# Dummy matmuls, the order of the denominators, the transposes and the down weights in a two-layer attention and FFN kernel

## The chip, the cores and the metric

One Trainium2 chip, eight cores, one program. Each core computes one batch entry alone, and nothing passes between cores. The metric is the device time of the slowest core in microseconds: 46.17 us, the median of 3 runs (46.16 to 46.3).

## The reference

```python
x = x + L0_xattn(layernorm(x), ctx)        # 16 heads of 8, softmax over 120 context rows, Wo, bo
x = x + L0_ffn(layernorm(x))               # 2 shared experts + top 4 of 16 routed ones, gelu, softmax gate
x = x + L1_xattn(layernorm(x), ctx, mask)  # one head of 128, masked softmax; Wq, Wk, Wv, Wo with biases
x = x + L1_ffn(layernorm(x))               # q, k, v each from a 16-leaf decision-tree FFN (depth 4), then
                                           # softmax(q k / sqrt(128)) v
```

x is 128 tokens by 128 features per core, the context 120 by 128, all in float32.

## The kernel before

There are no loops over tiles: 128 tokens lie on 128 partitions, and the whole program is one pass over four stages, written out by hand for each engine with semaphores. Each engine runs its list in order; `wait_ge` holds the engine and all that is behind it. TensorE writes eight PSUM banks, which are used again and again under several names.

Start. ScalarE and SyncE load x and the context (L293, L200), then SyncE the weights. TensorE runs five dummies of zeros, 128x512 (L517, the helper `warm`), while x is on its way. Then come FOLD (L525), the transpose of the centred x (L529, input x0b from L390, read as x0T by L300), the spread of rstd0 (L531; rstd0 is GpSimd's power of ve0, L388 and L247, the spread is copied by L302), the queries (L534) and qT0 (L398).

First attention. `scores(p)` for four groups (L539), `scoresT_of` (L544); VectorE takes negative maxima (L378). `less_max(p)` (L551) adds them to the transposed scores, ScalarE takes exponential p (L306), and `denominators(p)` and `values(p)` (both L558, through `attend`) sum it; both wait on s_p for exponential p. The last denominators lead to the reciprocal (L405), onT (L408), the product with the centred weights (L615) and the new stream x1c (L412). WOC (L595) is read as woc by ScalarE (L309), later CVO (L610, L311).

Between the stages the context products of the second attention are made (L612 to L626): kT1 and vT1, then aK, cB and vo. The stream is transposed (L623, read as x1cT, L318); its logits (L629) go through top (L416) and lshift (L419) on VectorE, and x1nT (L374) follows on the same engine. The expert products are `moe_up` (L640), with the gate's transpose (L651) behind the third group, gelu (L329), gating (L439) and `moe_down` (L655). The down weights are centred by GpSimd (L260, L262) from a sum by VectorE (L403). GpSimd then does rstd1, the masks and the value step.

Second attention and tree FFN follow, with dummies in the waits (from L666). In the tail `ffn_down` (L729) adds chunks of two matmuls each. Between them stand the scores of q and k (L756; k is VectorE's kT, L500) and the transpose of the exponential (L760, read by L359); behind the last chunk v is copied (L506), and L764 uses both.

## Time and profile before

| | before |
|---|---|
| median of 3 runs | 46.17 us |
| profiled execution, its own time | 45.68 us |
| span of its slowest core (core 3) | 43.9 us |
| spans of the eight cores | 41.6 to 43.9 us |
| TensorE busy | 38.2 us, 323 matmuls |
| VectorE, ScalarE, GpSimd busy | 22.7, 18.3, 16.3 us |

A span runs from the first to the last instruction of a core; what lies around it is 1.8 us in this execution. Times in the rows are microseconds from the start of that core's span. PE is TensorE's matmul, PEld its weight load, DVE VectorE, ACT ScalarE, POOL GpSimd. The number behind x counts instructions merged into one row; the duration is then from the first's start to the last's end. In brackets stands how long the engine sat idle before, and what ended that.

### The profile page before, as it was taken

Reading aid. Unit: us, or ns where it says so; the run is one execution under the profiler, and the core shown is the slowest. Engines: PE = TensorE matmul, PEld = TensorE weight load, DVE = VectorE, ACT = ScalarE, POOL = GpSimd, SP = SyncE. Lnnn points to the kernel's source line nnn. Section 1 sums busy time; section 2 is a strip of 40 time slices with the busy share of each in tenths; the row PEclk is TensorE's granted clock in tenths of the full one; section 3 lists DMA queues with packets and bytes.
Section 4 is the critical chain, followed back from the end, with each engine's and each line's share of the span. In section 5 each row is a group of like instructions: output and inputs, shape, how many; then the busy total and the mean of one; then the engine's idle time right before and its main releaser. Section 6 shows DMA issues by size and latency. Waiting matters only on the chain.

```text
span 43.9 us, 888 instructions; the slowest of 8 cores (41.6 to 43.9 us)
## 1 busy us (share of the span) xinstructions
PE 38.2 (87%) x323; PEld 29.0 (66%) x323; DVE 22.7 (52%) x60; ACT 18.3 (42%) x52; POOL 16.3 (37%) x43
## 2 busy tenths in 40 slices
PE   1998969999999997699999799999999999999400
PEld 1216643779778793699954152877999999995200
DVE  0025220599706453948971585256999993231310
ACT  0859600004890555899972321103892702006000
POOL 4997056000199018892005001900199580000000
PEclk9999999999999999999999999999999999999999
DMA  0123996999999999999810000000000000000001
GB/s 0 47 82 34 209 240 181 234 278 311 274 305 314 280 314 295 336 314 336 336 56 0 0 0 0 15 7 0 0 0 0 0 0 0 0 0 0 0 4 56
DMA packets 1503, 5.33 MB, mean 121 GB/s; under 512 B 175, under 2 KB 860, under 8 KB 1244
## 3 DMA queue, kind: packets, MB, share of 16 engines
q1 hardware_dynamic: 1356, 5.21, 40.7%
q10 hardware_dynamic: 144, 0.08, 0.6%
q8 instruction: 2, 0.03, 0.3%
q14 instruction: 1, 0.01, 0.1%
HBM read 5.22 MB, written 0.07 MB: 121 GB/s over the span
## 4 chain that ended last, share of the span: by engine, by line
PE 79%; DVE 6%; DMA 5%; issue 3%; ACT 2%; DVEq 0%
PE bank L729 13%; PE bank L714 11%; PE bank L640 5%; DMA xw<-in_x 5%; PE bank L558 5%; PE bank L655 5%; PE bank L539 5%; PE bank L517 4%; PE bank L544 4%; PE bank L551 3%; PE bank L690 2%; PE bank L534 2%; PE bank L525 2%; PE bank L595 1%; PE bank L764 1%
## 5 line engine op out<-in xcount | busy, mean ns | idle before, releaser
L517 PE MATMUL bank<-zero 128*128 128x512 f16 x19 | 6.3, 446 | 1.0 <-DVE zero L382 1.0
L289 POOL TENSOR_TENSOR hid<-biased,taken 128x512 f32<-128x512 f32 x3 | 3.9, 1284 | 3.8 <-ACT biased L347 3.7
L714 PE MATMUL bank<-x3nT,w_sb 128*128 128x128 f32 x40 | 5.2, 281 | 0.0
L347 ACT ACTIVATE biased<-bank,pc 128x128 f32<-128x128 f32 x12 | 3.4, 370 | 3.9 <-PE bank L714 3.9
L219 POOL TENSOR_TENSOR rstd<-ve,minushalf 128x1 f32<-128x1 f32 x3 | 1.7, 569 | 8.6 <-DVE ve L366 8.6
L714 PEld LDWEIGHTS bank<-x3nT,w_sb 128*128 128x128 f32 x40 | 4.7, 192 | 0.3 <-issue 0.2
L306 ACT ACTIVATE probT<-bank 120x512 f32<-120x512 f32 x4 | 2.3, 597 | 5.4 <-PE bank L551 5.3
L729 PE MATMUL bank<-hid,w_sb 128*128 128x128 f32 x32 | 3.7, 275 | 0.0
L729 PEld LDWEIGHTS bank<-hid,w_sb 128*128 128x128 f32 x32 | 3.7, 192 | 0.0
L491 DVE SCALAR_TENSOR_TENSOR hid<-biased,taken 128x512 f32<-128x512 f32 x3 | 3.5, 1166 | 0.1
L517 PEld LDWEIGHTS bank<-zero 128*128 128x128 f16 x19 | 2.1, 117 | 2.1 <-DVE zero L382 1.0
L378 DVE TENSOR_REDUCE negmax<-bank 128x4 bf16<-128x480 f32 x4 | 2.4, 650 | 2.1 <-PE bank L539 2.1
L640 PE MATMUL bank<-x1nT,up_sb 128*128 128x128 f32 x18 | 2.4, 279 | 0.7 <-DVE x1nT L374 0.7
L640 PEld LDWEIGHTS bank<-x1nT,up_sb 128*128 128x128 f32 x18 | 2.2, 194 | 0.9 <-issue 0.9
L544 PEld LDWEIGHTS bank<-qT,keys_by 32*120 32x120 f32 x32 | 2.0, 318 | 0.9 <-issue 0.9
L539 PE MATMUL bank<-keys_by,qT 32*128 32x480 f32 x8 | 2.0, 1083 | 0.4 <-DVE qT L398 0.4
L729 PE MATMUL bank<-w_sb,hid 128*128 128x128 f32 x16 | 2.3, 275 | 0.0
L262 POOL TENSOR_TENSOR downc<-down_sb,downc 128x1152 f32<-128x1152 f32 x1 | 2.1, 2130 | 0.1
L729 PEld LDWEIGHTS bank<-w_sb,hid 128*128 128x128 f32 x16 | 2.0, 191 | 0.0
L655 PE MATMUL bank<-downc,gated 128*128 128x129 f32 x16 | 2.0, 276 | 0.0
L260 POOL TENSOR_SCALAR downc<-dsum 128x9 f32<-128x9 f32 x1 | 0.3, 273 | 4.5 <-DVE dsum L403 4.5
L544 PE MATMUL bank<-qT,keys_by 32*120 32x128 f32 x32 | 1.9, 416 | 0.0
(177 smaller groups left out, 74.6 us busy)
## 6 DMA issues: line engine op xcount, KB each, us to landing
w_sb<-in_w SPq DMA_DIRECT2D x2, 1536.0 KB, 15.0
down_sb<-in_down SPq DMA_DIRECT2D x1, 576.0 KB, 6.0
up_sb<-in_up SPq DMA_DIRECT2D x1, 576.0 KB, 8.8
pc<-in_packc SPq DMA_DIRECT2D x1, 318.0 KB, 7.1
pv<-in_packv SPq DMA_DIRECT2D x1, 192.0 KB, 2.9
leafb_sb<-in_leafb SPq DMA_DIRECT2D x1, 192.0 KB, 9.3
xw<-in_x ACTq DMA_DIRECT2D x1, 74.0 KB, 2.2
ctxT_sb<-in_ctxT SPq DMA_DIRECT2D x1, 64.0 KB, 2.0
```

Source lines behind the costliest of these rows:

```text
L289: pool.tensor_tensor(hid[:, 4 * g:4 * g + 4, :], biased[:, 4 * g:4 * g + 4, :], taken_of(g), ALU.mult).then_inc(s_hp, 1)
L306: act.activation(probT[:, p, :], SCT[p][0:S2, :], ACT.Exp, scale=SCALE).then_inc(s_p, 1)
L347: last = act.activation(biased[:, k, :], FUP[g % 4][:, k % 4 * T:(k % 4 + 1) * T], ACT.Relu, bias=pc[:, C_B1 + k:C_B1 + k + 1])
L378: dve.tensor_reduce(negmax[:, p, :], SC[p][:, 0:GROUPS * S2].rearrange("t (j k) -> t j k", k=S2), AX.X, ALU.max, negate=True).then_inc(s_n ...
L491: dve.scalar_tensor_tensor(hid[:, 4 * g:4 * g + 4, :], biased[:, 4 * g:4 * g + 4, :], 0.0, taken_of(g), ALU.max, ALU.mult).then_inc(s_hv, 1)
L517: pe.matmul(where[:, :], zero[:, :].broadcast_to([128, 128]), zero[:, :].broadcast_to([128, 512]), start=True, stop=True)
L539: pe.matmul(SC[p][:, 0:GROUPS * S2], qT0[32 * p:32 * p + 32, :], keys_by[32 * p:32 * p + 32, :, :].rearrange("d j k -> d (j k)"), start=Tr ...
L544: pe.matmul(SCT[p][0:S2, j * T:(j + 1) * T], keys_by[32 * p:32 * p + 32, j, :], qT0[32 * p:32 * p + 32, :], start=(j == 0), stop=False, ti ...
L640: last = pe.matmul(UP[i][:, (c - c0) * T:(c - c0 + 1) * T], up0_sb[:, c * 128:(c + 1) * 128], src[:, :], start=True, stop=True)
L655: return pe.matmul(Y1[:, 0:DM], src[:, c, :], downc[:, c, :], start=first, stop=last)
L714: last = pe.matmul(FUP[g % 4][:, i * T:(i + 1) * T], w1_sb[:, c * 128:(c + 1) * 128], xnT[3][:, :], start=True, stop=True)
L729: return pe.matmul(FACC[net][:, 0:128], *((w, act) if net < 2 else (act, w)), start=start, stop=stop)
```

## The change

- TensorE: `warm` gets a width. One dummy of 256 columns stands behind the five, one of 128 behind L525, one of 256 behind L529, one of 384 behind L534.
- VectorE: x0b ahead of ve0. woc is read by VectorE behind the negative maxima, in place of ScalarE.
- TensorE: denominators 0, less_max 2, denominators 1, less_max 3, values 0, values 1 in this order. The banks of OT and DEN are swapped.
- TensorE: the transpose of the stream ahead of the second context product; the vo product behind the spread of rstd1, in another bank, with a wait for aK and cB. ScalarE: x1cT ahead of aK and cB; vo behind the gelus; x2cT ahead of lpart1. GpSimd: its steps in the order of these. TensorE waits for vo ahead of the dummies behind `moe_down`.
- GpSimd: the down weights in two instructions, chunks 0 to 5 ahead of rstd1 and 6 to 8 behind it. TensorE waits for both.
- Tail: two chunks between the fourth group and L756 in place of three, two behind L760 in place of one.

```diff
--- before.py
+++ after.py
@@ -182,7 +182,7 @@
         FOLD, X0T_P, RB0, QT0_P = bank[0], bank[1], bank[2], bank[3]
         SC, SCT = bank[4:8], bank[0:4]
         WOC_P, CVO_P = bank[4][:, 256:256 + DM], bank[0][:, 0:DM]
-        OT, DEN, CTXW, Y0, CTXP, VO = bank[5], bank[6], bank[4], bank[1], bank[7], bank[3]
+        OT, DEN, CTXW, Y0, CTXP = bank[6], bank[5], bank[4], bank[1], bank[7]
         XT1, LOG, RB1, UP, GATE, Y1 = bank[1], bank[2], bank[6], (bank[5], bank[4], bank[1], bank[2], bank[3]), bank[6], bank[0]
         XT2, S1, P1T_P, MIX1 = bank[1], bank[2], bank[3], bank[4]
         XT3, RB3, NODE = bank[5], bank[6], bank[7]
@@ -259,22 +259,25 @@
             pool.wait_ge(s_dsum, 1)
             pool.tensor_scalar(downc[:, :, D:DM], dsum[:, :, None], 1.0 / D, None, ALU.mult).then_inc(s_dmean, 1)
             pool.wait_ge(s_dmean, 1)
-            pool.tensor_tensor(downc[:, :, 0:D], down0_sb[:, :, :], downc[:, :, D:DM].broadcast_to([128, CHUNKS0, D]), ALU.subtract
-                               ).then_inc(s_downc, 1)
-
+            def centre_down(c0, c1):
+                pool.tensor_tensor(downc[:, c0:c1, 0:D], down0_sb[:, c0:c1, :], downc[:, c0:c1, D:DM].broadcast_to([128, c1 - c0, D]),
+                                   ALU.subtract).then_inc(s_downc, 1)
+
+            centre_down(0, 6)
             pool.wait_ge(s_pc, 16)
             rstd_of(1)
+            centre_down(6, CHUNKS0)
             pool.tensor_scalar(mscale[:, :], mask_sb[:, :], SCALE, None, ALU.mult).then_inc(s_mk, 1)
             pool.tensor_scalar(mneg[:, :], mask_sb[:, :], -NEG, NEG, ALU.mult, ALU.add).then_inc(s_mk, 1)
 
-            pool.wait_ge(s_cpr, 3)
+            pool.wait_ge(s_cpr, 4)
             pool.wait_ge(s_mk, 2)
             pool.tensor_tensor(aKm[:, :], aK[:, :], mscale[:, :], ALU.mult).then_inc(s_mk, 1)
-            pool.wait_ge(s_cpr, 5)
             pool.tensor_tensor(cmask0[:, :], cB[:, :], mscale[:, :], ALU.mult).then_inc(s_mk, 1)
-            pool.tensor_scalar(vom[:, D:DM], vosum[:, :], 1.0 / D, None, ALU.mult).then_inc(s_vom, 1)
             pool.wait_ge(s_mk, 4)
             pool.tensor_tensor(cmask[:, :], cmask0[:, :], mneg[:, :], ALU.add).then_inc(s_mk, 1)
+            pool.wait_ge(s_cpr, 5)
+            pool.tensor_scalar(vom[:, D:DM], vosum[:, :], 1.0 / D, None, ALU.mult).then_inc(s_vom, 1)
             pool.wait_ge(s_vom, 1)
             pool.tensor_scalar(vom[:, 0:D], vo[:, :], vom[:, D:DM], None, ALU.subtract).then_inc(s_vom, 1)
             rstd_of(2)
@@ -305,20 +308,16 @@
                 act.wait_ge(s_sT, p + 1)
                 act.activation(probT[:, p, :], SCT[p][0:S2, :], ACT.Exp, scale=SCALE).then_inc(s_p, 1)
 
-            act.wait_ge(s_wocp, 1)
-            act.activation(woc[:, :], WOC_P[:, :], ACT.Copy).then_inc(s_woc, 1)
             act.wait_ge(s_cvop, 1)
             act.activation(cvoc[:, :], CVO_P[:, :], ACT.Copy).then_inc(s_cvoc, 1)
             for i, dst, kw in ((0, kT1, {"bias": pc[:, C_BK:C_BK + 1]}), (1, vT1, {"bias": pc[:, C_BV:C_BV + 1]})):
                 act.wait_ge(s_cp, 2)
                 act.activation(dst[:, :], CTXW[:, i * 128:i * 128 + S2], ACT.Identity, **kw).then_inc(s_cpr, 1)
+            act.wait_ge(s_xcTp, 1)
+            act.activation(xcT[1][:, :], XT1[:, 0:T], ACT.Copy).then_inc(s_xcT, 1)
             act.wait_ge(s_cp, 4)
             act.activation(aK[:, :], CTXP[:, 0:S2], ACT.Copy).then_inc(s_cpr, 1)
-            act.wait_ge(s_xcTp, 1)
-            act.activation(xcT[1][:, :], XT1[:, 0:T], ACT.Copy).then_inc(s_xcT, 1)
             act.activation(cB[:, :], CTXP[:, 128:128 + S2], ACT.Copy).then_inc(s_cpr, 1)
-            act.wait_ge(s_cp, 5)
-            act.activation(vo[:, :], VO[0:S2, 0:D], ACT.Copy, accum_out=vosum[:, :]).then_inc(s_cpr, 1)
             act.wait_ge(s_lsh, 1)
             act.activation(lexp[:, :], lshift[:, :], ACT.Exp).then_inc(s_lexp, 1)
 
@@ -328,11 +327,13 @@
                 act.wait_ge(s_up, i + 1)
                 act.activation(gelu[:, c0:c1, :].rearrange("p c t -> p (c t)"), UP[i][:, 0:(c1 - c0) * T], ACT.Gelu).then_inc(s_ge, 1)
 
+            act.wait_ge(s_cp, 5)
+            act.activation(vo[:, :], CTXP[0:S2, 256:256 + D], ACT.Copy, accum_out=vosum[:, :]).then_inc(s_cpr, 1)
             act.activation(tiny[:, 2:3], tiny[:, 0:1], ACT.Exp)
+            act.wait_ge(s_xcTp, 2)
+            act.activation(xcT[2][:, :], XT2[:, 0:T], ACT.Copy).then_inc(s_xcT, 1)
             act.wait_ge(s_leaf, 2)
             act.activation(lpart[1][:, :, :], lres[:, :, :], ACT.Copy).then_inc(s_leaf, 1)
-            act.wait_ge(s_xcTp, 2)
-            act.activation(xcT[2][:, :], XT2[:, 0:T], ACT.Copy).then_inc(s_xcT, 1)
             act.wait_ge(s_ax, 1)
             act.activation(p1[:, :], s1[:, :], ACT.Exp, bias=s1max[:, :]).then_inc(s_ae, 1)
             act.wait_ge(s_apT, 1)
@@ -385,9 +386,9 @@
             dve.wait_ge(s_ln0, 1)
             dve.bn_aggr(mv[:, :], stats[:, :]).then_inc(s_ln0, 1)
             dve.wait_ge(s_ln0, 2)
+
+            dve.tensor_scalar(x0b[:, 0:D], x_sb[:, :], mv[:, 0:1], None, ALU.subtract).then_inc(s_x0c, 1)
             dve.tensor_scalar(ve0[:, :], mv[:, 1:2], EPS, None, ALU.add).then_inc(s_ln0, 1)
-
-            dve.tensor_scalar(x0b[:, 0:D], x_sb[:, :], mv[:, 0:1], None, ALU.subtract).then_inc(s_x0c, 1)
             dve.wait_ge(s_same, 3)
             dve.wait_ge(s_fold, 1)
             dve.tensor_tensor(wqk[:, :].rearrange("d (p j e) -> d j p e", p=PER, e=HD),
@@ -399,6 +400,8 @@
             for p in range(PER):
                 negative_max(p)
 
+            dve.wait_ge(s_wocp, 1)
+            dve.tensor_copy(woc[:, :], WOC_P[:, :]).then_inc(s_woc, 1)
             dve.wait_ge(s_down0, 16)
             dve.tensor_reduce(dsum[:, :], down0_sb[:, :, :], AX.X, ALU.add).then_inc(s_dsum, 1)
             dve.wait_ge(s_den, 1)
@@ -511,27 +514,31 @@
 
         @block.tensor
         def _(pe):
-            def warm(count, where=bank[7]):
+            def warm(count, where=bank[7], width=512):
 
                 for _ in range(count):
-                    pe.matmul(where[:, :], zero[:, :].broadcast_to([128, 128]), zero[:, :].broadcast_to([128, 512]), start=True,
+                    pe.matmul(where[:, 0:width], zero[:, :].broadcast_to([128, 128]), zero[:, :].broadcast_to([128, width]), start=True,
                               stop=True)
 
             pe.wait_ge(s_zero, 1)
             warm(5)
+            warm(1, width=256)
 
             pe.wait_ge(s_x, 16)
             pe.wait_ge(s_wqt, 1)
             pe.matmul(FOLD[:, 0:D], wqt[:, :, :].rearrange("k h e -> k (h e)"),
                       xw[:, None, X_WK:X_WK + HD].broadcast_to([128, HEADS, HD]), start=True, stop=True).then_inc(s_fold, 1)
+            warm(1, width=128)
             pe.wait_ge(s_id, 2)
             pe.wait_ge(s_x0c, 1)
             pe.transpose(X0T_P[:, 0:T], x0b[:, 0:D], ident[:, :]).then_inc(s_x0Tp, 1)
+            warm(1, width=256)
             pe.wait_ge(s_r0, 1)
             pe.transpose(RB0[:, 0:T], rstd[:, 0:1].broadcast_to([T, 128]), ident[:, :]).then_inc(s_rb0p, 1)
             pe.wait_ge(s_wqk, 1)
             pe.wait_ge(s_x0T, 1)
             pe.matmul(QT0_P[:, 0:T], wqk[:, :], x0T[:, :], start=True, stop=True).then_inc(s_qp, 1)
+            warm(1, width=384)
             pe.wait_ge(s_qT0, 1)
             pe.wait_ge(s_keys, GROUPS)
 
@@ -594,11 +601,11 @@
             pe.wait_ge(s_center, 2)
             pe.matmul(WOC_P[:, :], pv[:, V_WO:V_WO + 128], center[:, :], start=True, stop=True).then_inc(s_wocp, 1)
             less_max(1)
+            denominators(0)
             less_max(2)
-            denominators(0)
+            denominators(1)
+            less_max(3)
             values(0)
-            less_max(3)
-            denominators(1)
             values(1)
             denominators(2)
             denominators(3)
@@ -615,27 +622,24 @@
             pe.matmul(Y0[:, 0:DM], onT[:, :], cvoc[:, :], start=False, stop=True).then_inc(s_y0, 1)
             pe.wait_ge(s_cpr, 1)
             pe.matmul(CTXP[:, 0:S2], pc[:, C_AQ:C_AQ + 128], kT1[:, :], start=True, stop=True).then_inc(s_cp, 1)
-            pe.matmul(CTXP[:, 128:128 + S2], pc[:, C_BQ:C_BQ + 1].broadcast_to([128, 128]), kT1[:, :], start=True, stop=True
-                      ).then_inc(s_cp, 1)
-
             pe.wait_ge(s_id, 2)
             pe.wait_ge(s_xc, 1)
             pe.transpose(XT1[:, 0:T], xc[1][:, 0:D], ident[:, :]).then_inc(s_xcTp, 1)
-            pe.wait_ge(s_cpr, 2)
-            pe.matmul(VO[0:S2, 0:D], vT1[:, :], pc[:, C_AO:C_AO + 128], start=True, stop=False)
-            pe.matmul(VO[0:S2, 0:D], pc[:, C_BO1:C_BO1 + 1].broadcast_to([D, S2]), ident[:, :], start=False, stop=True
+            pe.matmul(CTXP[:, 128:128 + S2], pc[:, C_BQ:C_BQ + 1].broadcast_to([128, 128]), kT1[:, :], start=True, stop=True
                       ).then_inc(s_cp, 1)
             pe.wait_ge(s_xcT, 1)
             pe.matmul(LOG[:, 0:EXPERTS], xcT[1][:, :], pc[:, C_RT:C_RT + EXPERTS], start=True, stop=True).then_inc(s_lg, 1)
             pe.wait_ge(s_r, 1)
             pe.transpose(RB1[:, 0:T], rstd[:, 1:2].broadcast_to([T, 128]), ident[:, :]).then_inc(s_rb, 1)
+            pe.wait_ge(s_cpr, 4)
+            pe.matmul(CTXP[0:S2, 256:256 + D], vT1[:, :], pc[:, C_AO:C_AO + 128], start=True, stop=False)
+            pe.matmul(CTXP[0:S2, 256:256 + D], pc[:, C_BO1:C_BO1 + 1].broadcast_to([D, S2]), ident[:, :], start=False, stop=True
+                      ).then_inc(s_cp, 1)
 
             def moe_up(i, src):
                 c0, c1 = GELUS[i]
                 if UP[i] is LOG:
                     pe.wait_ge(s_rest, 1)
-                if UP[i] is VO:
-                    pe.wait_ge(s_cpr, 5)
                 for c in range(c0, c1):
                     last = pe.matmul(UP[i][:, (c - c0) * T:(c - c0 + 1) * T], up0_sb[:, c * 128:(c + 1) * 128], src[:, :],
                                      start=True, stop=True)
@@ -649,7 +653,7 @@
 
                     pe.wait_ge(s_gate, 1)
                     pe.transpose(GATE[:, 0:T], gate[:, :, :].rearrange("t e r -> t (e r)"), ident[:, :]).then_inc(s_gsp, 1)
-            pe.wait_ge(s_downc, 1)
+            pe.wait_ge(s_downc, 2)
 
             def moe_down(c, src, first, last):
                 return pe.matmul(Y1[:, 0:DM], src[:, c, :], downc[:, c, :], start=first, stop=last)
@@ -663,6 +667,7 @@
             last.then_inc(s_y1, 1)
 
 
+            pe.wait_ge(s_cpr, 5)
             warm(2)
             pe.wait_ge(s_xc, 2)
             pe.transpose(XT2[:, 0:T], xc[2][:, 0:D], ident[:, :]).then_inc(s_xcTp, 1)
@@ -750,15 +755,15 @@
             ffn_up(5)
             for g in range(4):
                 ffn_down(g)
-            ffn_down(4, 0, 3)
+            ffn_down(4, 0, 2)
             pe.wait_ge(s_q, 1)
             pe.wait_ge(s_k, 1)
             pe.matmul(SS[:, 0:T], qT[:, :], kT[:, :], start=True, stop=True).then_inc(s_ss, 1)
-            ffn_down(4, 3, 4)
-            ffn_down(5, 0, 3)
+            ffn_down(4, 2, 4)
+            ffn_down(5, 0, 2)
             pe.wait_ge(s_se, 1)
             pe.transpose(P2T_P[:, 0:T], p2[:, :], ident[:, :]).then_inc(s_spT, 1)
-            ffn_down(5, 3, 4)
+            ffn_down(5, 2, 4)
             pe.wait_ge(s_sT2, 1)
             pe.wait_ge(s_v, 1)
             pe.matmul(MIX2[:, 128:128 + D], p2T[:, :], v[:, :], start=True, stop=True).then_inc(s_so, 1)
```

## Rows read from the trace of the kernel before

**Rows 1.** The page's chain that ended last: share of the span by engine

```profile
PE 79%; DVE 6%; DMA 5%; issue 3%; ACT 2%; DVEq 0%
```

**Rows 2.** The list of cores: span and mean granted clock

```profile
core 1: 41.6 us, clock 1.000
core 2: 43.5 us, clock 1.000
core 3: 43.9 us, clock 1.000
```

**Rows 3.** Core 3, TensorE's timeline: start, duration, engine, line, operation, count

```profile
0.98 2.32 PE L517 MATMUL bank<-zero 128*128 128x512 f16 x5 [0.98 <-DVE zero L382]
3.49 0.77 PE L525 MATMUL bank<-xw,wqt 128*128 128x128 f32 x2 [0.19 <-ACT wqt L295]
...
4.99 0.77 PE L534 MATMUL bank<-x0T,wqk 128*128 128x128 f32 x2
6.14 1.98 PE L539 MATMUL bank<-keys_by,qT 32*128 32x480 f32 x8 [0.38 <-DVE qT L398]
```

**Rows 4.** The same for core 1

```profile
4.90 0.46 PE L534 MATMUL bank<-x0T,wqk 128*128 128x128 f32 x2
5.74 1.09 PE L539 MATMUL bank<-keys_by,qT 32*128 32x480 f32 x8 [0.39 <-DVE qT L398]
```

**Rows 5.** Core 3, timeline of all engines, 3.5 to 6 us

```profile
3.58 0.15 DVE L388 TENSOR_SCALAR ve<-mv 128x1 f32<-128x1 f32 x1
3.65 0.28 DVE L390 TENSOR_SCALAR x0b<-xw,mv 128x128 f32<-128x128 f32 x1
...
5.02 0.28 ACT L302 ACTIVATE rb<-bank 128x128 f32<-128x128 f32 x1 [0.18 <-PE bank L531]
```

**Rows 6.** Core 2, TensorE's timeline, 9.8 to 13.4 us

```profile
11.06 0.43 PE L558 MATMUL bank<-probT,ones 120*32 120x128 f32 x8
11.28 0.43 PE L558 MATMUL bank<-probT,vpad 120*32 120x128 f32 x8
11.63 0.43 PE L551 MATMUL bank<-identh,negmax 128*120 128x128 f16 x4
12.00 0.43 PE L558 MATMUL bank<-probT,ones 120*32 120x128 f32 x8
```

**Rows 7.** Core 2, ScalarE's timeline, 10.3 to 13.3 us

```profile
10.32 1.59 ACT L306 ACTIVATE probT<-bank 120x512 f32<-120x512 f32 x3 [4.92 <-PE bank L551]
12.11 0.60 ACT L306 ACTIVATE probT<-bank 120x512 f32<-120x512 f32 x1 [0.20 <-PE bank L551]
```

**Rows 8.** Core 1, ScalarE's timeline, 8 to 11.3 us

```profile
8.10 1.65 ACT L306 ACTIVATE probT<-bank 120x512 f32<-120x512 f32 x3 [3.00 <-PE bank L551]
10.10 0.60 ACT L306 ACTIVATE probT<-bank 120x512 f32<-120x512 f32 x1 [0.34 <-PE bank L551]
```

**Rows 9.** Core 3, timeline of all engines, 12 to 19.3 us

```profile
12.20 2.13 POOL L262 TENSOR_TENSOR downc<-down_sb,downc 128x1152 f32<-128x1152 f32 x1
...
16.18 0.27 ACT L316 ACTIVATE aK<-bank 128x120 f32<-128x120 f32 x1 [0.54 <-PE bank L618]
...
16.34 0.27 ACT L318 ACTIVATE x1cT<-bank 128x128 f32<-128x128 f32 x1
...
17.97 1.35 PE L640 MATMUL bank<-x1nT,up_sb 128*128 128x128 f32 x10 [0.75 <-DVE x1nT L374]
...
18.01 0.45 DVE L425 TENSOR_SCALAR selected<-rest 128x16 f32<-128x16 f32 x1
```

**Rows 10.** Core 3, timeline of all engines, 38.1 to 42 us

```profile
38.15 0.29 DVE L500 COPY kT<-bank 128x128 f32<-128x128 f32 x1 [1.54 <-PE bank L729]
38.56 0.30 PEld L756 LDWEIGHTS bank<-kT,qT 128*128 128x128 f32 x2
...
40.09 0.39 PE L729 MATMUL bank<-w_sb,hid 128*128 128x128 f32 x2
...
40.52 0.29 DVE L506 COPY v<-bank 128x128 f32<-128x128 f32 x1 [0.45 <-PE bank L729]
```

## The prediction

> **What bounds the kernel now.** I read the chain of waits first. TensorE holds 79% of the span, so what moves time is how fast TensorE runs and where it stands still [rows 1]. The list of cores came next: core 3 sets the time at 43.9 us, core 2 is typical at 43.5 us, core 1 is done after 41.6 us with the same program [rows 2]. What gives core 1 its 2.3 us is in TensorE's timelines. In core 3 the pair of L534 takes 0.77 us and the eight score matmuls of L539 take 1.98 us [rows 3]; in core 1 the same work takes 0.46 and 1.09 us [rows 4]. A factor near two in the same instructions is the clock: 1.2 GHz in core 3, 2.4 GHz in core 1. (The granted clock in the list of cores reads 1.000 for both, so the durations have to tell.) Core 1 has the full clock before L534; six of the eight cores show 1.98 us for the scores (core 3's row stands for them) and get it later. Ahead of that all cores ran the same five wide dummies, 2.32 us, and then small matmuls with waits between them [rows 3]. So the largest term is not a step of the algorithm but when the slowest of eight cores gets its clock.
>
> **Narrow dummies.** Four are added: 256 columns before L525, 128 behind it, 256 behind L529, 384 behind L534. Five of 512 columns took 2.32 us with the tail of the last, some 0.43 us each, so at 1.2 GHz the new ones cost 0.21, 0.11, 0.21 and 0.32 us. The first ends at 0.98 + 2.32 + 0.21 = 3.51 us with its tail and L525 starts at 3.49: nothing. The second stands ahead of L529, whose input x0b comes 0.07 us earlier since it changes places with ve0 (3.58 against 3.65) [rows 5]. L525 has only just streamed then, so the 0.11 us shows but for some 0.03: L529 is 0.08 us later, bounds 0 and 0.11. The third hides behind the wait for rstd0. ve0 is 0.07 us later, so rstd0's copy ends at 5.02 + 0.28 + 0.07 = 5.37 [rows 5], and L534 ends at 5.76: nothing. The fourth lies in the gap from 5.76 to L539 at 6.14, in which VectorE makes qT0; without that cover it would cost 0.32. Price on the path: 0.08 us.
>
> What they may buy is read from core 1. If the clock rises while L539 runs, the slowest core trails core 1 by the late start, 6.14 + 0.08 - 5.74 = 0.48 us, and by up to half of 1.98 - 1.09 = 0.89 us: 0.5 to 0.9 us, where core 3 now trails by 2.3 us. If the clock rises no earlier than it does in core 2, nothing is bought. No row shows how much more work is wanted for it.
>
> **Denominators.** The order behind the scores was less_max 1, less_max 2, denominators 0, values 0, less_max 3; it becomes less_max 1, denominators 0, less_max 2, denominators 1, less_max 3. denominators(0) waits for the first exponential, so less_max(2) and (3) are now queued behind that wait on TensorE, and ScalarE's exponentials 2 and 3 wait for them. By core 2's rows [rows 6]: denominators 0 start at 11.06 us; a group of this kind and the switch to less_max takes 11.63 - 11.28 = 0.35; less_max and the switch back take 12.00 - 11.63 = 0.37; from less_max(3)'s start to exponential 3 it is 12.11 - 11.63 = 0.48 [rows 7]. New: 11.06 + 0.35 (then less_max 2) + 0.37 (denominators 1) + 0.35 (less_max 3) + 0.48 = 12.61 us against 12.11: 0.50 us later. The last denominators wait for exponential 3, and on them hang the reciprocal and all that follows, so it is all on the path. Where the clock is high early, the first exponential starts at 8.10 and the fourth at 10.10 [rows 8]. It ends after 0.60, and 11.06 - 10.32 - 0.60 = 0.14 later its denominators start: 8.10 + 0.60 + 0.14 + 0.35 + 0.37 + 0.35 + 0.48 = 10.39, 0.29 us later. Bounds: 0 if the switches overlap, 0.60, one whole exponential, if they cost more. I take 0.50 with a late clock and 0.29 with an early one. Moving values 0 and 1 costs nothing: they fall into TensorE's wait for exponential 3.
>
> **woc to VectorE.** One small copy, queued after the last negative_max and ahead of the sum over down0 and the reciprocal. The reciprocal's input comes only after exponential 3, later than the sum is done: nothing, and up to 0.3 (the copy's own length) if down0 or WO came late enough to hold VectorE's queue.
>
> **Stream transposed first.** L618 leaves the front of the transpose, aK that of x1cT. x1cT starts at 16.34 only because aK took ScalarE at 16.18 [rows 9]; released by the transpose alone I put it near 16.25. That passes through logits, top and lshift to x1nT: 0.09 us gained, bounds 0 and 0.16. The vo product moves behind the spread of rstd1, into TensorE's wait of 0.75 us for x1nT [rows 9]. It is four matmuls of 0.12 us at most; its wait for cpr 4 stops moe_up too, but aK and cB are read by then. If that cover is gone, up to 0.48 us. The vo read goes behind the gelus on ScalarE and pushes the table load by about a third of a microsecond; x2cT waits for TensorE long after. TensorE's new wait for cpr 5, with the transpose of x2 queued behind it, is met while moe_down runs.
>
> **Down weights in two parts.** 2.13 us of GpSimd from 12.20 [rows 9] become 1.4 and 0.7. The whole was done at 14.33, before rstd1's input, so rstd1 gains nothing; the second part now stands before mscale, aKm and cmask, which are wanted only in the next attention, and its own wait (downc 2) ends before moe_down. What it can touch is VectorE's chain to the gate: selected took 0.45 us there [rows 9], longer than its size asks for. The term is 0, bounds -0.1 and +0.3.
>
> The Trainium skill (SBUF — State Buffer, Who interferes with whom) has VectorE and GpSimd lock each other out of a shared port for a whole instruction. The row of selected agrees with that; by the rule a part of 0.7 us on GpSimd beside the gate's chain could hold the gate, and L651 with it, for most of that, and the forecast would be 45.3.
>
> **The tail.** Two chunks instead of three stand ahead of L756, two instead of one behind L760. L756's weights load at 38.56 us, 0.12 after kT ends at 38.44 [rows 10]: it waits for kT as it is, and dropping a chunk wins at most 0.03 us. The extra chunk between L760 and v's copy is two matmuls of 0.12 us (ten of this form take 1.35 us [rows 9] and two 0.39, the tail in both: (1.35 - 0.39) / 8). v's copy, now at 40.52 behind its only chunk, comes 0.24 - 0.03 = 0.21 us later, and L764 waits for v. 0.21 us lost, bounds 0.1 and 0.24.
>
> **The sum.** Early clock: 41.6 + (0.5 to 0.9) + 0.29 + 0.21 - 0.09 = 42.5 to 42.9 us for the slowest core, 1.0 to 1.4 under 43.9. The profiled execution took 45.68 us, so 44.3 to 44.7; the median of the runs is 46.17, half a microsecond above, and the same gain off it gives 44.8 to 45.2. I take 44.8, where both meet.
>
> **The rivals.** (a) The slowest core's clock still rises late. For it: a wait for x0T of some 0.1 us and about 0.2 us before L539 stay open, and one slow core of eight is enough, since the slowest sets the time. Then 43.5 + 0.08 + 0.50 + 0.21 - 0.09 = 44.2 us, 0.3 over today's 43.9: 46.0 from the profiled time, 46.5 from the median, say 46.4. This one ends slower; it decides as soon as one core passes the scores at 1.2 GHz. (b) All cores rise as core 1 does: 41.6 + 0.08 + 0.41 = 42.1 us, 43.9 to 44.4, say 44.2. (c) Late clock, but the interleaving costs nothing because the switches overlap: 46.4 - 0.4 = 46.0, about no change.
>
> The Trainium skill (TensorE: Matmul & The Clock Gate, Part 4: PE-mode transpose) says that transposes do not count as busy for the clock as matmuls do. Two of the early instructions, L529 and L531, are transposes; no row here tells their part, and by that rule (a) would be likelier, with its 46.4 us.
>
> **Chances.** Forecast 0.42, (b) 0.12, (a) 0.34, (c) 0.12. Less than 0.3%, 0.14 us, can't be told from no change. Faster: 0.42 + 0.12 and 0.04 from (c), 0.58. Same: 0.14, from (a) and (c). Slower: 0.28. The range 44.1 to 46.6 takes in the forecast, (a) and (c), and (b); the forecast's own range is 44.3 to 45.3.
>
> **What would show it.** In the changed kernel: L539 at about 1.1 to 1.6 us in all eight cores, and spans of 42 to 43 us with little spread; exponential 2 starting about half a microsecond after 1 ends, less_max groups alternating with denominators; x1cT directly behind its transpose; TensorE idle between the last chunk and L756, and v's copy later against L756. Wrong if a core still shows 1.98 us for the scores, or if the exponentials run back to back.

## The result, and the profile after

The changed kernel takes **46.36 us** (median of 20 runs, 46.1 to 46.97) against 46.09 for the kernel before in the same runs (45.58 to 46.3): a ratio of 1.0091, 95% interval 1.0061 to 1.012, so slower by 0.9%. I had put 44.8 us as likeliest, a gain; the outcome is rival (a). The profiled execution took 46.24 us. All intervals here and below leave out executions of more than 1.5% above the fastest of the same kernel; where the times of a kernel fall on two levels these are partly the slower level, so the median of all executions is given too, and the text goes by that.

The page of after, in the order of [rows 1]: its head, the busy times, the share of the chain by engine.

```profile
span 44.1 us, 897 instructions; the slowest of 8 cores (42.0 to 44.2 us)
PE 39.1 (89%) x327; PEld 29.0 (66%) x327; DVE 22.8 (52%) x61; ACT 18.0 (41%) x51; POOL 16.6 (38%) x44
PE 82%; DVE 6%; issue 3%; ACT 3%; DVEq 0%
```

The list of cores (span, mean granted clock), answering to [rows 2]:

```profile
core 0: 44.1 us, clock 0.998
core 1: 42.1 us, clock 1.000
core 2: 44.2 us, clock 0.999
core 3: 42.4 us, clock 1.000
core 4: 42.1 us, clock 1.000
core 5: 42.0 us, clock 0.996
core 6: 42.4 us, clock 1.000
core 7: 44.1 us, clock 0.996
```

Five cores at 42.0 to 42.4 us and three at 44.1 to 44.2, where before had two and six. Core 2, TensorE's timeline, answering to [rows 3] and [rows 6]:

```profile
0.98 2.53 PE L520 MATMUL bank<-zero 128*128 128x512 f16 x6 [0.98 <-DVE zero L383]
3.42 0.77 PE L529 MATMUL bank<-xw,wqt 128*128 128x128 f32 x2
...
4.96 0.77 PE L540 MATMUL bank<-x0T,wqk 128*128 128x128 f32 x2
5.52 0.53 PE L520 MATMUL bank<-zero 128*128 128x384 f16 x1
6.12 1.98 PE L546 MATMUL bank<-keys_by,qT 32*128 32x480 f32 x8
...
11.04 0.43 PE L565 MATMUL bank<-probT,ones 120*32 120x128 f32 x8 [0.28 <-ACT probT L309]
11.40 0.43 PE L558 MATMUL bank<-identh,negmax 128*120 128x128 f16 x4
11.76 0.43 PE L565 MATMUL bank<-probT,ones 120*32 120x128 f32 x8
12.12 0.43 PE L558 MATMUL bank<-identh,negmax 128*120 128x128 f16 x4
```

The scores in core 3 of the same execution:

```profile
6.13 1.09 PE L546 MATMUL bank<-keys_by,qT 32*128 32x480 f32 x8 [0.18 <-DVE qT L399]
```

The same eight matmuls at the same moment take 1.98 us in one core and 1.09 in the other: 1.2 GHz and 2.4 GHz, and both cores had run the same dummies. Core 3's L540 still took 0.77 us, so the clock rose in it between L540 and L546; so it did in core 6. In cores 1, 4 and 5 it had risen before L540, which took 0.46 us there, as in the two early cores of before. Core 1:

```profile
5.00 0.46 PE L540 MATMUL bank<-x0T,wqk 128*128 128x128 f32 x2
```

So five cores pass the scores at 2.4 GHz and three do not.

ScalarE's timeline, exponentials of core 2 and then of core 3 ([rows 7] and [rows 8]):

```profile
10.30 1.10 ACT L309 ACTIVATE probT<-bank 120x512 f32<-120x512 f32 x2 [4.87 <-PE bank L558]
11.87 1.32 ACT L309 ACTIVATE probT<-bank 120x512 f32<-120x512 f32 x2 [0.47 <-PE bank L558]
```

```profile
8.49 1.10 ACT L309 ACTIVATE probT<-bank 120x512 f32<-120x512 f32 x2 [3.05 <-PE bank L558]
10.06 1.32 ACT L309 ACTIVATE probT<-bank 120x512 f32<-120x512 f32 x2 [0.47 <-PE bank L558]
```

A wait of 0.47 us now stands between the second and the third exponential. The last starts at 11.87 + 1.32 - 0.60 = 12.59 in core 2. From the first exponential to the last it is 2.29 us in both cores, where it was 12.11 - 10.32 = 1.79 with the late clock and 2.00 with the early one: 0.50 and 0.29 longer.

Core 2, timeline of all engines, around the gate ([rows 9]) and in the tail ([rows 10]):

```profile
16.14 0.30 PE L627 MATMUL bank<-ident,x1c 128*128 128x128 f32 x1
...
16.48 0.28 ACT L317 ACTIVATE x1cT<-bank 128x128 f32<-128x128 f32 x1 [0.65 <-PE bank L627]
...
17.02 0.83 POOL L263 TENSOR_TENSOR downc<-down_sb,downc 128x384 f32<-128x384 f32 x1
...
17.24 0.18 DVE L419 MAX8 top<-bank 128x8 f32<-128x16 f32 x1 [0.91 <-PE bank L631]
...
17.46 0.29 DVE L422 TENSOR_SCALAR lshift<-bank,top,rstd 128x16 f32<-128x16 f32 x1
...
17.93 0.54 POOL L270 TENSOR_SCALAR mscale<-pc 128x120 f32<-128x120 uint8 x1
...
18.15 0.17 DVE L428 TENSOR_SCALAR selected<-rest 128x16 f32<-128x16 f32 x1
...
38.28 0.29 DVE L503 COPY kT<-bank 128x128 f32<-128x128 f32 x1 [1.54 <-PE bank L734]
...
40.21 0.62 PE L734 MATMUL bank<-w_sb,hid 128*128 128x128 f32 x4
...
40.87 0.29 DVE L509 COPY v<-bank 128x128 f32<-128x128 f32 x1 [0.68 <-PE bank L734]
```

x1cT follows its own transpose. selected takes 0.17 us where it took 0.45. From kT to v it is 2.59 us, where it was 40.52 - 38.15 = 2.37.

**Outside the span.** The profiled execution took 46.24 us with a slowest span of 44.2: 2.0 us lie around it, where before had 1.8. Over the 20 executions of after the time less the slowest span is 1.87 to 2.12 us (median 2.0), and over the 50 executions of before that ran beside the experiments it is 1.78 to 1.93 (median 1.85). So about 0.15 us of the loss lies outside the spans, where no row shows it.

**How often a core is late.** In the 20 executions of after there are 8 x 20 = 160 core spans: 52 are 44.1 us or more, and every execution has at least one of them. The time is that of the slowest core, so a gain in five cores is no gain.

Before had more than two kinds. Of the 400 core spans of those 50 executions 75 are below 42.7 us, 260 lie from 42.7 to 43.9, and 65 are 44.0 or more. The 15 executions without one of those 65 took 45.45 to 45.83 us, nearly all of the other 35 46.07 to 46.28. The profiled one, 45.68 us, was of the fewer, and that is the half microsecond by which the median stood above it. TensorE in core 2 and then in core 3 of before, behind the rows shown, tells two kinds apart:

```profile
9.85 0.43 PE L551 MATMUL bank<-identh,negmax 128*120 128x128 f16 x4
10.12 0.44 PE L595 MATMUL bank<-center,pv 128*128 128x129 f32 x2
```

```profile
9.76 0.68 PE L551 MATMUL bank<-identh,negmax 128*120 128x128 f16 x4
10.23 0.73 PE L595 MATMUL bank<-center,pv 128*128 128x129 f32 x2
```

Both were late for the scores, but core 3 still ran at 1.2 GHz at 10.23 us, where core 2 had risen. So another moment of rising exists, and core 3's 43.9 us against 43.5 is its price. That the spans of 44.0 to 44.4 are a rise still later fits, but no profile holds such a core.

### The profile page after: what moved, and what is told of

It reads as the page before. It is cut to its first block, busy times and chain, and to the rows that moved or that the text cites. A ratio compares the mean times of both kernels' runs of the same rounds, so it can differ in the third digit from the quotient of the medians.

```text
span 44.1 us, 897 instructions; the slowest of 8 cores (42.0 to 44.2 us)
## 1 busy us (share of the span) xinstructions
PE 39.1 (89%) x327; PEld 29.0 (66%) x327; DVE 22.8 (52%) x61; ACT 18.0 (41%) x51; POOL 16.6 (38%) x44
## 4 chain that ended last, share of the span: by engine, by line
PE 82%; DVE 6%; issue 3%; ACT 3%; DVEq 0%
PE bank L734 13%; PE bank L719 11%; PE bank L520 10%; PE bank L565 5%; PE bank L644 5%; PE bank L659 5%; PE bank L546 4%; PE bank L551 4%; PE bank L558 3%; PE bank L695 2%; PE bank L529 2%; PE bank L540 1%; ACT probT L309 1%; PE bank L769 1%; PE bank L622 1%
## 5 line engine op out<-in xcount | busy, mean ns | idle before, releaser
L520 PE MATMUL bank<-zero 128*128 128x512 f16 (+3 forms) x23 | 7.8, 441 | 1.0 <-DVE zero L383 1.0
L520 PEld LDWEIGHTS bank<-zero 128*128 128x128 f16 x23 | 2.7, 123 | 2.4 <-issue 1.1
L263 POOL TENSOR_TENSOR downc<-down_sb,downc 128x768 f32<-128x768 f32 (+1 forms) x2 | 2.3, 1158 | 0.1
L546 PE MATMUL bank<-keys_by,qT 32*128 32x480 f32 x8 | 2.0, 1080 | 0.1
L442 DVE TENSOR_TENSOR gated<-gelu,bank 128x256 f32<-128x256 f32 x4 | 1.4, 415 | 1.1 <-ACT gelu L328 1.1
```

The source lines that it names most:

```text
L520: pe.matmul(where[:, 0:width], zero[:, :].broadcast_to([128, 128]), zero[:, :].broadcast_to([128, width]), start=True, stop=True)
L546: pe.matmul(SC[p][:, 0:GROUPS * S2], qT0[32 * p:32 * p + 32, :], keys_by[32 * p:32 * p + 32, :, :].rearrange("d j k -> d (j k)"), start=Tr ...
```

## The experiments

In "old_both" and all that follow it, the order of the denominators and the chunks of the tail are those of before, and the rest is after's, unless said. A core is called late here when its scores take 1.98 us.

**The dummies alone,** in the kernel before: the four behind the five wide ones, L525, L529 and L534.

```diff
             warm(5)
+            warm(1, width=256)
...
+            warm(1, width=128)
...
+            warm(1, width=256)
...
+            warm(1, width=384)
```

> The kernel before with the four narrow dummies and nothing else. Theory A (the dummies bring most cores their full clock before the scores, cost nothing on the path, and one late core of eight still sets the time): cores fall into two groups, early ones at 41.4 to 41.8 us and late ones at 43.3 to 43.6 us, the scores of L539 still start at 6.1 to 6.2 us, and the time is 45.6 to 45.9 us, 0 to 0.4 under before. Rival B (the dummies stand in front of real work): the scores start 0.1 us or more later and the time is 0.1 us or more above before. Rival C (they do nothing for the clock): as many late cores as before, the same time.

45.51 us against 46.16 (43.88, then 45.41 to 45.61), a larger gain than the 0 to 0.4 us expected. Three cores had the clock before the scores and five were late (lines of TensorE, cores 0 and 2: busy us, mean ns of one):

```profile
L543 PE MATMUL bank<-keys_by,qT 32*128 32x480 f32 x8 | 1.1, 613 | 0.2 <-DVE qT L398 0.2
```

```profile
L543 PE MATMUL bank<-keys_by,qT 32*128 32x480 f32 x8 | 2.0, 1083 | 0.1
```

The dummies gain 0.65 us by themselves, with late cores in five executions of six. Of the 48 core spans 36 are below 42.7 us, twelve from 43.5 to 43.7, and none 44.0 or more. What the time gained is this last kind: it is gone, and the ordinary late core now sets the time. The whole change is slower, so the rest of it costs more than they give.

**The old order of the denominators, the old tail, and both,** in the kernel after.

```diff
             less_max(1)
-            denominators(0)
             less_max(2)
-            denominators(1)
-            less_max(3)
+            denominators(0)
             values(0)
+            less_max(3)
+            denominators(1)
             values(1)
```

```diff
-            ffn_down(4, 0, 2)
+            ffn_down(4, 0, 3)
...
-            ffn_down(4, 2, 4)
-            ffn_down(5, 0, 2)
+            ffn_down(4, 3, 4)
+            ffn_down(5, 0, 3)
...
-            ffn_down(5, 2, 4)
+            ffn_down(5, 3, 4)
```

> The changed kernel with less_max, denominators and values in their old order. Theory A (the new order holds exponentials 2 and 3 back by half a microsecond on the path): 0.45 to 0.5 us less than the changed kernel, 45.85 to 45.95 us, exponentials 0 to 2 back to back again. Rival (the wait is hidden behind the reciprocal's other inputs or the woc copy): under 0.1 us gained.

> The changed kernel with three chunks ahead of the last scores and one behind the last transpose, as before. Theory A (the chunk moved behind the transpose delays v's copy by two matmuls): 0.2 us less than the changed kernel, 46.1 to 46.2 us; kT to v's copy 2.37 us instead of 2.59. Rival (the end is bound by the exponential and its transpose): no difference, 46.3 to 46.4 us.

> The changed kernel with both the old order of the denominators and the old tail; what is left are the dummies, x0b first, woc on VectorE, the stream's order and the down weights in two parts. Theory A (the two losses add): 0.65 to 0.7 us less than the changed kernel, 45.6 to 45.75 us, below the kernel before. Rival (they overlap): 45.9 us.

The order: 45.8 us; two of its six executions, 44.56 and 44.71, had no core above 42.7 us, the others took 45.70 to 46.04, some 0.45 under after. The tail: 46.16, 0.20 under after, ratio 1.0023 to before (0.997 to 1.0075); kT to v is 2.37 us again. Both: 45.60 (45.58 to 45.80), 0.76 under after, ratio 0.9909 (0.9858 to 0.996). The two add, at about the size that the stages show. (45.8 is the median of all six; the interval of its ratio to before, 0.9605 to 0.9781, goes by its two executions without a late core, and is no measure of the order.) Old_both, late core 4, shows the first three exponentials without a wait between them again:

```profile
10.49 1.58 ACT L309 ACTIVATE probT<-bank 120x512 f32<-120x512 f32 x3 [4.97 <-PE bank L558]
12.28 0.60 ACT L309 ACTIVATE probT<-bank 120x512 f32<-120x512 f32 x1 [0.20 <-PE bank L558]
```

**The rest of the change alone:** old_both without the four dummies.

```diff
-            warm(1, width=256)
-            warm(1, width=128)
-            warm(1, width=256)
-            warm(1, width=384)
```

> The changed kernel with old denominators, old tail and without the four dummies: x0b first, woc on VectorE, the stream's order and the down weights in two parts remain. Theory A (these are worth 0.06 us from x1c to x1nT and the rest is hidden): 0 to 0.1 us under before. Rival (the second part of the down weights holds the gate): slower than before by 0.1 us or more.

46.17 us against 46.09, ratio 1.0062 (1.0011 to 1.0113). All eight cores are late for the scores (core 2):

```profile
L542 PE MATMUL bank<-keys_by,qT 32*128 32x480 f32 x8 | 2.0, 1083 | 0.4 <-DVE qT L399 0.4
```

Its stages show 0.06 us gained (x1c to x1nT 1.98 us against 2.04) and x1nT to x2c unchanged at 4.93. The time has before's two levels: 45.66 to 45.93 us in the five executions without a core of 44.0 us or more, 46.16 and up in the seven with one. Before, beside it, had 45.45 to 45.79 and 46.07 and up. So what is left of the change isn't 0 to 0.1 us under before, as expected, but some 0.1 us over it on each level. The spans don't show that: it is again around them, 1.88 to 2.14 us (median 2.04) against 1.79 to 1.91, while dummies_only, built on before, stays at 1.81 to 1.93. The four dummies, the order and the tail are thereby out as the cause; which of x0b first, woc, the stream's order and the down weights costs the 0.15 to 0.2 us there was not tried. Without the dummies early cores are no more frequent than in before: 12 of 96, against 75 of 400.

**Which switch costs: all less_max first,** in old_both.

```diff
             less_max(2)
+            less_max(3)
             denominators(0)
             values(0)
-            less_max(3)
             denominators(1)
```

> The changed kernel with the old tail and all four less_max ahead of denominators 0. Theory A (exponential 3 waits for less_max 3, so nothing should stand before it): exponentials back to back, the fourth starts 0.25 us earlier than in the kernel before in a late core, and the time is 0.2 to 0.25 us under the version with the old order, 45.4 to 45.55 us. Rival (after that the reciprocal waits for something else, the values or the sum over down0): no gain over the old order.

45.15 us, ratio 0.9807 (0.9694 to 0.9921). In the profiled execution the scores of its slowest cores took 1.6 us, none 2.0; two executions, without a core above 42.6, took 44.50 and 44.67, the others 45.14 to 45.33, against 45.6 for old_both with a late core. In a core with the early clock, first exponential to reciprocal is 3.10 us against 3.13, so hardly anything is gained there. The gain would then be in late cores, whose spans are 43.4 to 43.8 us in old_both and 43.1 to 43.4 here; no profile of this version holds one with 1.98 us, so this is read from the spans.

**More work before the scores:** 640 and 896 columns behind the queries in old_both, and one more dummy of 128 behind the spread of rstd0.

```diff
...
+            warm(1, width=128)
...
-            warm(1, width=384)
+            warm(1)
+            warm(1, width=128)
```

(fill_896: width=384 in the last line.)

> The version with old denominators and old tail, and more dummies: 640 columns instead of 384 behind the queries, and one of 128 behind the spread of rstd0. Theory A (what is missing for the last cores is work in the waits from L531 to the scores): fewer late cores than with 384, and in executions where none is left the slowest core is at 42.0 to 42.6 us; the scores start up to 0.1 us later. Time 44.3 us if no core stays late, 45.7 us if one does. Rival C (when a core gets its clock does not depend on this work): as many late cores, 45.7 us or a little more.

> As fill_640, with 896 columns behind the queries. They need 0.75 us at 1.2 GHz and end about 0.25 us after qT0 is there, so every core's scores start later by 0.2 to 0.3 us. Theory A: no late cores in nearly all executions, spans of 42 to 42.8 us, time 44.3 to 44.6 us, ratio to before about 0.96 to 0.97. Rival C: late cores remain and the time is 45.9 to 46.1 us.

45.01 us (44.42, 44.45, 44.46, 45.57, 45.84, 47.17), ratio 0.9714 (0.9627 to 0.9801), and 44.52 us (44.33 to 44.58 four times, 45.87, 46.53), ratio 0.9714 (0.9639 to 0.979). In the profiled execution with 640 no core is late, though in three the scores take 1.15 to 1.41 us: the clock rises in the middle of them. With 896 only core 5 is late, and in its timeline the input came late too.

```profile
4.69 0.50 PEld L529 LDWEIGHTS bank<-xw,wqt 128*128 128x128 f32 x2 [1.88 <-DMA xw<-in_x]
...
7.73 1.98 PE L548 MATMUL bank<-keys_by,qT 32*128 32x480 f32 x8
```

The times fall on two levels: 44.33 to 44.58 us in the seven executions in which no core is above 42.7, 45.57 and more in the others. Of 48 core spans 33 are below 42.7 us in old_both, 40 here with 640 columns, 44 with 896. One kernel's six executions say little: less_max_first, with the 384 columns of old_both, has 40 of 48 as well, and old_tail, with the same, 27. All kernels together say more. Early are 235 of 336 spans in the seven experiments with 384 columns (0.70), 80 of 96 in the two with 640 (0.83) and 89 of 96 in the two with 896 (0.93). So more work shifts the share of early cores, and with it the share of executions on each level.

**The narrowest case: no fourth dummy,** in old_both.

```diff
-            warm(1, width=384)
```

> old_both without the dummy of 384 columns behind the queries. Theory A (work in the waits decides how many cores get the clock before the scores, and this is the longest wait): more late cores than the two of old_both, though fewer than the eight without any dummy; the late ones at 43.5 to 43.8 us, time 45.6 to 46.1 us. Rival (only the dummies ahead of L529 matter): as many late cores as in old_both and 45.6 us.

45.77 us (45.68 to 46.65), 0.17 above old_both. In the profile two of eight cores were late, as in old_both; over the six executions 27 of 48 spans are below 42.7 us against 33. The direction is the expected one, but old_tail has 27 of 48 with this dummy in place, so the run doesn't decide.

**Denominators together behind all less_max,** in old_both.

```diff
             less_max(2)
-            denominators(0)
-            values(0)
             less_max(3)
+            denominators(0)
             denominators(1)
-            values(1)
+            values(0)
             denominators(2)
+            values(1)
             denominators(3)
```

> Like old_both, but less_max 1 to 3 first and then denominators 0 and 1, values 0, denominators 2, values 1, denominators 3, values 2 and 3. In less_max_first the fourth exponential started 0.40 us earlier in an early core (9.76 against 10.16) and the reciprocal only 0.03 us earlier. Theory A (there the last denominators stood behind a queue of values on TensorE, so the reciprocal now follows exponential 3): first exponential to reciprocal 2.8 us instead of 3.1, time 0.3 us under old_both, 45.3 us with a late core, 44.2 without. Rival (the reciprocal waits for something else on VectorE, woc and the sum over down0): no change against less_max_first.

45.47 us (44.35, then 45.38 to 45.68). In late core 1 the four exponentials run back to back and the reciprocal comes 12.90 - 10.28 = 2.62 us behind the first, against 2.93: 0.31 gained.

```profile
10.28 2.08 ACT L309 ACTIVATE probT<-bank 120x512 f32<-120x512 f32 x4 [4.72 <-PE bank L558]
```

```profile
12.90 0.96 DVE L408 RECIPROCAL rden<-bank 128x128 f32<-128x128 f32 x1 [0.79 <-PE bank L565]
```

In early core 4 it is 11.25 - 8.16 = 3.09 against 3.13, where 2.8 was expected: next to nothing gained. TensorE and VectorE of core 4:

```profile
8.23 1.50 PE L558 MATMUL bank<-identh,negmax 128*120 128x128 f16 x12
```

```profile
7.48 1.77 DVE L379 TENSOR_REDUCE negmax<-bank 128x4 bf16<-128x480 f32 x3
```

The twelve less_max matmuls take 1.50 us here and 0.83 in late core 1, since less_max(3) waits for VectorE's last negative maximum, done at 7.48 + 1.77 = 9.25. The denominators now stand behind that wait. With the early clock VectorE's reduces bind this stage; with the late one TensorE does. In the time 0.13 of the 0.31 us shows, and less_max_first, which keeps denominators 0 and values 0 together, is no slower (late level 45.14 to 45.33 us against 45.38 to 45.68). So the gain may lie in having less_max(3) early alone; that the denominators stand together is not shown to add to it.

**The tail with all chunks ahead of the transpose of p2,** in old_both.

```diff
             ffn_down(4, 3, 4)
-            ffn_down(5, 0, 3)
+            ffn_down(5)
...
-            ffn_down(5, 3, 4)
```

> Like old_both, but all chunks ahead of the last transpose, so none is left behind it. Theory A (v's copy is what the last product waits for, and each chunk behind the transpose costs 0.22 us of it): kT to v's copy about 2.1 us instead of 2.37, transposed probabilities and v at the same time, 0.15 to 0.2 us under old_both, 45.4 us with a late core. Rival (the exponential sets the end and the extra chunk holds its transpose back): no gain or 0.1 us lost.

45.41 us (45.34 to 45.57), ratio 0.9869 (0.9823 to 0.9915), 0.19 under old_both. VectorE of core 3:

```profile
35.96 0.29 DVE L503 COPY kT<-bank 128x128 f32<-128x128 f32 x1 [1.54 <-PE bank L734]
...
38.01 0.29 DVE L509 COPY v<-bank 128x128 f32<-128x128 f32 x1
```

2.05 us from kT to v, against 2.37 before and 2.59 after. The last product now waits for p2T instead of v, but from kT to that product it is still 0.32 less (38.45 - 35.96 = 2.49 us, against 40.78 - 37.97 = 2.81 in old_both's core 4). The time shows 0.19 of it.

**All of these together,** with 640, 896 and 1152 columns behind the queries.

```diff
             warm(1)
-            warm(1, width=128)
+            warm(1, width=384)
```

The edits of fill_640, den_first and tail_five in one kernel; then for 896 the diff above, and for 1152 warm(2) in place of warm(1), with the 128 behind it kept.

> fill_640 with the order of den_first and the tail of tail_five. If the terms add: 0.45 to 0.5 us under fill_640 wherever its time lies, 44.0 us with no late core, 45.2 us with one; ratio to before 0.95 to 0.96 for the first. If the order and the clock interact (the negative maxima bind an early core): 44.2 us.

> best with 896 columns behind the queries in place of 640. Theory A (work in the waits is what late cores lack): late level, about 45.1 us, in at most one execution of six, else 44.0 to 44.4 us. Rival C (the dummies beyond a point do nothing): late level as often as with 640 columns.

> best with 1152 columns behind the queries: 0.96 us at 1.2 GHz, so the scores of a core without the full clock start 0.5 us later, at 6.6 us. Theory A: no late core in any execution, all within 44.2 to 44.7 us. Rival C: a late core would now be at 43.6 us of span and the time at 45.6 us or more.

640: 45.07 us (44.38, then 44.93 to 45.23), ratio 0.9727 (0.9651 to 0.9804); five of six executions have a late core, and the sixth is at 44.38, not at the 44.0 of terms that simply add. 896: 44.37 us (44.11 to 44.38 four times, 45.42, 45.58), ratio 0.9619 (0.9557 to 0.9681). 1152: 44.42 us (43.71 to 44.98), ratio 0.9553 (0.9454 to 0.9651), which goes by two of its executions; of its 48 core spans one reaches 43.0 us. By all executions the two are at 44.37 / 46.18 = 0.961 and 44.42 / 46.18 = 0.962. Core 0 of the last:

```profile
5.74 1.17 PE L520 MATMUL bank<-zero 128*128 128x512 f16 x3
6.84 1.09 PE L548 MATMUL bank<-keys_by,qT 32*128 32x480 f32 x8
```

Its scores start at 6.84 us, 0.7 later than after's, with VectorE's qT ready before. That wait costs less than one late core. Both beat the two kernels; between them six executions don't decide.

## Why the prediction was wrong

**The step that failed** is the one behind the sum's first term, 0.5 to 0.9: "If the clock rises while L539 runs, the slowest core trails core 1 by the late start", on which I put 0.42 and from which 44.8 came. It did rise ahead of the scores in five cores. In three it did not, and their scores took 1.98 us as before. I had read core 1 and core 3 as two kinds of core, and asked whether the dummies would carry the second kind over. The runs show a draw instead, with no fixed set of moments: the clock rises before L540 in cores 1, 4 and 5 of after, between L540 and the scores in cores 3 and 6, within the scores in three cores of fill_640, behind them in the late ones. 52 of 160 core spans are late, and if each core drew by itself, all eight would be early in (108/160)^8 = 0.04 of the executions; it was 0 of 20. "One slow core of eight is enough" stood in rival (a), with 0.34. It should have had most of the chance, since all that the trace could promise was another share of early cores. What the dummies did buy, 0.65 us (0.57 by old_both against stream_only), came from a kind of core that my one profile did not hold: its slowest was 43.9 us, and I left the gap to the median unexplained.

The Trainium skill (TensorE: Matmul & The Clock Gate, Part 4: PE-mode transpose) pointed to (a), but the runs don't test its reason: no kernel here took the transposes away.

**The dummies' price.** L529 to the scores is 6.12 - 3.42 = 2.70 us in core 2, against 2.65 by [rows 3]: 0.05, where I had 0.08 with bounds 0 and 0.11. The fourth ends at 6.05, ahead of L546, and is hidden as said.

**Denominators.** 0.50 and 0.29 us were forecast for the two clocks, and the exponentials show 0.50 and 0.29. Taking the order back gave about 0.45 in the time. Rival (c), overlapping switches, is out.

**woc to VectorE.** Costed at nothing; no run undid it alone, and first exponential to reciprocal in old_denominators is 2.93 us (late clock), as before.

**Stream first.** -0.09 with bounds 0 and 0.16; the stage shows -0.06, the time doesn't (stream_only). The gate itself ends 0.28 us earlier, since selected takes 0.17 instead of 0.45, but x1nT to x2c stays at 4.93: the gate isn't what is waited for.

**Down weights.** Nothing, as forecast, with 0.83 us for the second part instead of 0.7. By the rule of the Trainium skill (SBUF — State Buffer, Who interferes with whom) the port lock meets a VectorE instruction only where it uses the shared pair, not one that reads PSUM and at most one tensor in SBUF. So that MAX8 (0.18 us) and lshift (0.29), whose data come from a PSUM bank, ran at their usual length inside its record, 17.02 to 17.85, agrees with the rule and is no test of it; selected, which reads SBUF, came behind it. For 45.3 us nothing is left.

The short selected has an explanation in dummies_only, where the list of GpSimd is that of before. Core 2 and then core 1:

```profile
17.70 0.44 POOL L272 TENSOR_TENSOR aKm<-aK,mscale 128x120 f32<-128x120 f32 x1
17.71 0.46 DVE L425 TENSOR_SCALAR selected<-rest 128x16 f32<-128x16 f32 x1
```

```profile
15.95 0.17 DVE L425 TENSOR_SCALAR selected<-rest 128x16 f32<-128x16 f32 x1
16.02 0.44 POOL L272 TENSOR_TENSOR aKm<-aK,mscale 128x120 f32<-128x120 f32 x1
```

Where aKm starts 0.01 to 0.02 us ahead, selected ends with it after 0.45 us; where selected is first, it takes 0.17. So it is in all eight cores of before (0.45 to 0.46, aKm first) and of dummies_only (0.45 to 0.46 in six, 0.17 in two). In core 2 of after mscale starts 0.22 us ahead of selected and doesn't hold it; why it doesn't stays open.

**The tail.** 0.21 forecast, 0.22 in the trace (2.59 against 2.37), 0.20 in the time. In tail_five the opposite move gains 0.19 us.

**The sum.** For (a) it gave 44.2 us of span; the late cores took 44.1 to 44.2. For (b), all early, 42.1; the early cores took 42.0 to 42.4. These terms held. The 46.4 us of time for (a) meets the 46.36 measured by luck. It lay between two sums: 46.0, which is 44.2 with the 1.8 us around the span kept, and 46.5, which adds the loss to a median set by cores of 44.0 us and more that the dummies were to remove. What lies around the span was put at no change without a reason, and it grew to 2.0. The choice between the cases failed, and so did the reading of the median.

Open: why one core's clock rises before the scores and another's after them on the same instructions, what the cores of 44.0 us and more in before did, and what in after adds 0.15 us outside the spans.

## What to carry to other kernels

On eight cores look at the spans of all cores over many executions, not one profile, and count how many are late before costing an edit that helps each core with some chance: the time follows the last core. A reorder in front of a dependent wait has a price that durations of groups and switches give to 0.05 us, but it must be worked out at both clocks, since TensorE binds at one and VectorE at the other. Undo a change part by part: here one part gained 0.65 us, two others lost 0.76, and the rest lost some 0.1 where the spans don't show it. So set the time beside the slowest span as well.

## What the runs showed of the hardware that I had not expected

- Whether a core has 2.4 GHz at its scores varies from core to core and execution to execution. Core spans below 42.7 us: 12 of 96 in stream_only, 75 of 400 before, 36 of 48 in dummies_only, 44 of 48 with 896 columns behind the queries, 47 of 48 in best_1152.
- One kernel has two levels of time for that reason: 44.11 to 44.38 and 45.42 to 45.58 us in best_896, 44.38 and 44.93 to 45.23 in best.
- Alternating groups of less_max (128 x 120, four matmuls) and denominators (120 x 32, eight) follow each other every 0.36 us in after (11.04, 11.40, 11.76, 12.12). In den_first, late core 1, the reciprocal comes 0.31 us sooner with like groups put together; other groups moved there too, so that the change of shape costs this is not shown.
- Whether selected, an instruction of VectorE on 16 columns, takes 0.45 us or 0.17 hangs on 0.1 us: 0.45 if aKm of GpSimd has started, 0.17 if it starts behind (before and dummies_only).
